# Row scores two banks behind the key scores, and another order of SyncE's transfers, in an attention pipeline

**Trace summary.** How to read it: one execution, slowest core, us unless ns; L and a number is a source line. 1 busy time by engine, 2 the same in 40 slices (tenths; PEclk the granted TensorE clock), 3 DMA queues, 4 the chain that set the end, 5 groups by cost and what they waited for, 6 DMA issues and landing times. The chain is left out here.

```text
span 3650.2 us, 73793 instructions
## 1 busy us (share of the span) xinstructions
PE 2989.8 (82%) x27030; PEld 2629.9 (72%) x27030; DVE 1954.2 (54%) x4983; ACT 1331.6 (36%) x2996; POOL 957.4 (26%) x1645
## 2 busy tenths in 40 slices
PE   4789888988888878499997377878787777869999
PEld 3677777777777767499997266666566666659999
DVE  3666666666666557533332455656565655444443
ACT  1333333434334421233332144444344444423333
POOL 3323323333233237400001332333232333100000
PEclk8899999999999965599999688989898888889999
DMA  4565665656656443211211455556565656411111
GB/s 114 129 138 128 139 143 122 146 134 137 148 124 139 95 147 109 84 57 57 60 53 54 96 112 119 120 121 123 113 126 111 131 114 126 85 55 53 45 52 39
DMA packets 323505, 383.31 MB, mean 105 GB/s; under 512 B 57346, under 2 KB 293282, under 8 KB 310914
## 3 DMA queue, kind: packets, MB, share of 16 engines
q1 hardware_dynamic: 308738, 358.08, 42.5%
q0 software_dynamic: 9472, 19.38, 1.9%
q10 hardware_dynamic: 4992, 1.82, 0.2%
HBM read 247.55 MB, written 129.76 MB: 103 GB/s over the span
## 5 line engine op out<-in xcount | busy, mean ns | idle before, releaser
L643 DVE TENSOR_REDUCE a_mx<-a_ps_b 128x2 f32<-128x394 f32 (+1 forms) x1024 | 573.3, 565 | 550.4 <-PE a_ps_b L729 541.0
L724 PE MATMUL a_ps_b<-a_KT,a_QT 96*128 96x197 bf16 (+1 forms) x3072 | 375.8, 233 | 348.6 <-DMA a_KT<-scratch 339.6
L453 ACT ACTIVATE a_probs<-a_ps_c 128x394 f32<-128x394 f32 (+1 forms) x1024 | 501.1, 504 | 434.3 <-PE a_ps_c L729 356.4
L724 PEld LDWEIGHTS a_ps_b<-a_KT,a_QT 96*128 96x128 bf16 (+1 forms) x3072 | 247.3, 110 | 401.2 <-DMA a_KT<-scratch 355.7
L769 PE MATMUL a_ps_work<-a_xs,a_wqk 128*96 128x394 f32 x1280 | 366.1, 427 | 46.9 <-DVE a_rest L625 27.8
L724 PE MATMUL a_ps_c<-a_QT,a_KT 99*128 99x197 bf16 (+1 forms) x3072 | 375.1, 233 | 3.3 <-DMA a_QT<-a_mT 1.9
L769 PEld LDWEIGHTS a_ps_work<-a_xs,a_wqk 128*96 128x96 f32 x1280 | 239.3, 203 | 114.7 <-DVE a_rest L625 55.1
L729 PE MATMUL a_ps_b<-a_mask_q,a_ident_b 128*128 128x256 bf16 (+1 forms) x1024 | 315.3, 308 | 0.0
L729 PE MATMUL a_ps_c<-a_mask_k,a_ident_b 128*128 128x256 bf16 (+1 forms) x1024 | 309.7, 302 | 0.0
L724 PEld LDWEIGHTS a_ps_c<-a_QT,a_KT 99*128 99x128 bf16 (+1 forms) x3072 | 211.8, 109 | 100.3 <-issue 59.9
L395 POOL TENSOR_TENSOR a_parts<-a_rest,a_parts 96x788 bf16<-96x788 f32 x128 | 204.8, 1600 | 186.3 <-ACT a_parts L477 186.1
(11 more groups left out here) (182 smaller groups left out, 5722.8 us busy)
## 6 DMA issues: line engine op xcount, KB each, us to landing
scratch<-a_parts SPq DMA_DIRECT2D x384, 147.8 KB, 4.1
a_QT<-scratch SPq DMA_DIRECT2D x384, 147.8 KB, 4.7
a_KT<-scratch SPq DMA_DIRECT2D x384, 147.8 KB, 3.7
a_patches<-in_patches SPq DMA_DIRECT2D x99, 480.0 KB, 4.2
h_attn<-a_y SPq DMA_DIRECT2D x128, 96.0 KB
e_x<-sorted_x SPq DMA_DIRECT2D x37, 288.0 KB, 2.8
sorted_y<-e_y SPq DMA_DIRECT2D x37, 288.0 KB, 2.2
f_h<-h_attn SPq DMA_DIRECT2D x33, 288.0 KB, 3.0
```

Of the source, the lines that this page charges most:

```text
L453: nc.scalar.activation(dst[:, heads[0]:heads[0] + n], ps_c[k % 2][0:size, 0:n * width].rearrange("p (h q) -> p h q", h=n), ACT.Exp, scale= ...
L643: nc.vector.tensor_reduce(mx[0:size, g, t, heads[0]:heads[0] + n], ps_b[k % 2][0:size, 0:n * width].rearrange("p (h q) -> p h q", h=n), AX ...
L724: mm(bank[0:l1 - l0, n * width:(n + 1) * width], left[0:depth, hd, at + l0:at + l1], right[0:depth, hd, at + r0:at + r1], start=(n == 0), ...
```

**Starting point.**

- median of three runs: 3655.77 us (3652.24 to 3657.53)
- the profiled execution, its own time: 3652.06 us
- its span: 3650.2 us
- PE / PEld busy: 2989.8 (82%) / 2629.9 (72%) us
- DVE / ACT / POOL busy: 1954.2 (54%) / 1331.6 (36%) / 957.4 (26%) us
- DMA, mean over the span: 105 GB/s

**Reference program.**

```python
h = tokens(x)                                   # (64, 197, 192)
h = h + attn0(layernorm(h))                     # with rotation of Q and K
h = h + experts(layernorm(h))
h = h + attn1(layernorm(h))                     # without rotation
h = h + ffn(layernorm(h))

def attn(x):
    Q, K, V = rope(x @ Wq.T), rope(x @ Wk.T), x @ Wv.T      # rope in attn0 only
    scores = einsum('bthd,bshd->bhts', Qh, Kh) / 4, masked above the diagonal
    return einsum('bhts,bshd->bthd', softmax(scores), Vh) @ Wo.T
```

**Modification.** The row scores, and with them VectorE's maxima, run two banks later: in slot u of a step the core takes row bank u - 2 of stage M's pair, and in slots 0 and 1 the last two banks of the pair that has moved on to stage O. SyncE does its four `keep` calls near the end of its step and takes the writes and reads of the parts in another order. Calls on GpSimd, ScalarE, VectorE and TensorE around the maxima and the tiles are moved by one or two slots. No operation is added or removed.

```diff
+        LATER = 2
...
                 next_tile(0)
                 residuals(v)
-                keep(tile_at(s, 0))
+                write(i, 0, HI)
                 next_tile(1)
-                write(i, 0, HI)
                 write(i, 0, MID)
                 stack(i, 0, HI)
                 write(i, 1, HI)
+                write(i, 0, LO)
                 stack(i, 0, MID)
-                keep(tile_at(s, 1))
-                write(i, 0, LO)
                 stack(i, 1, HI)
-                next_tile(2)
                 write(i, 1, MID)
                 stack(i, 0, LO)
+                write(i, 1, LO)
+                stack(i, 1, MID)
+                stack(i, 1, LO)
+                next_tile(2)
                 store(v, 0)
-                stack(i, 1, MID)
-                write(i, 1, LO)
                 next_tile(3)
-                keep(tile_at(s, 2))
-                stack(i, 1, LO)
+                for n in range(4):
+                    keep(tile_at(s, n))
                 store(v, 1)
-                keep(tile_at(s, 3))
...
+                third_part(i, 1)
                 maxima(m, 0)
-                third_part(i, 1)
...
-                maximum(m, 0)
+                def largest(u):
+                    maximum(*((o, NK - LATER + u) if u < LATER else (m, u - LATER)))
+                largest(0)
                 rotate(i, 0)
-                maximum(m, 1)
+                largest(1)
...
-                def both(k):
-                    key_scores(o, k)
-                    row_scores(m, k)
+                def both(u):
+                    key_scores(o, u)
+                    row_scores(*((o, NK - LATER + u) if u < LATER else (m, u - LATER)))
                 both(0)
                 project_qk(i, 0)
                 both(1)
...
                 both(4)
-                transpose_maxima(o, 1)
                 project_qk(i, 3)
                 both(5)
+                transpose_maxima(o, 1)
                 weigh_values(v, 1)
...
-                both(11)
+                both(12)
                 transpose_maxima(m, 0)
-                both(12)
                 transpose_outputs(o, 0)
```

More of the change, by code:

```diff
@@ L529, in _ @@
                 first_part_of(i, 2)
-                maxima(o, 1)
                 first_part(i, 0)
@@ L534, in _ @@
                 exponentials(o, 5)
+                maxima(o, 1)
+                second_part(i, 0)
                 outputs(v, 1)
-                second_part(i, 0)
                 exponentials(o, 6)
+                first_part(i, 1)
                 exponentials(o, 7)
-                first_part(i, 1)
                 first_part_of_tile(tile_at(s, 0))
@@ L544, in _ @@
                 normalized(v, 1)
+                exponentials(o, 10)
                 value(i, 0)
-                exponentials(o, 10)
                 outputs(o, 0)
+                exponentials(o, 11)
                 first_part_of_tile(tile_at(s, 1))
-                exponentials(o, 11)
+                exponentials(o, 12)
                 maxima(m, 0)
-                exponentials(o, 12)
                 exponentials(o, 13)
-                first_part_of_tile(tile_at(s, 2))
                 exponentials(o, 14)
                 normalized(o, 0)
+                first_part_of_tile(tile_at(s, 2))
                 value(i, 1)
@@ L669, in _ @@
                 i, m, o, v = (pair(s, stage) for stage in (PR, M, O, Y))
-                maximum(m, 0)
+                def largest(u):
+                    maximum(*((o, NK - LATER + u) if u < LATER else (m, u - LATER)))
+                largest(0)
                 rotate(i, 0)
-                maximum(m, 1)
+                largest(1)
                 rotate(i, 1)
-                maximum(m, 2)
+                largest(2)
                 statistics(tile_at(s, 0))
-                maximum(m, 3)
+                largest(3)
                 rotate(i, 2)
-                maximum(m, 4)
+                largest(4)
                 rotate(i, 3)
                 normalize(tile_at(s, 0))
-                maximum(m, 5)
+                largest(5)
                 without_first(i, 0)
-                maximum(m, 6)
+                largest(6)
                 statistics(tile_at(s, 1))
+                largest(7)
                 divide(v, 1)
-                maximum(m, 7)
                 without_first(i, 1)
                 second_part_of_tile(tile_at(s, 0))
-                maximum(m, 8)
+                largest(8)
                 residual(v, 0)
                 normalize(tile_at(s, 1))
-                maximum(m, 9)
-                maximum(m, 10)
+                largest(9)
+                largest(10)
+                largest(11)
+                second_part_of_tile(tile_at(s, 1))
                 statistics(tile_at(s, 2))
-                maximum(m, 11)
-                second_part_of_tile(tile_at(s, 1))
+                largest(12)
                 normalize(tile_at(s, 2))
-                maximum(m, 12)
+                largest(13)
                 divide(o, 0)
-                maximum(m, 13)
+                largest(14)
                 residual(v, 1)
+                largest(15)
                 second_part_of_tile(tile_at(s, 2))
-                maximum(m, 14)
                 statistics(tile_at(s, 3))
-                maximum(m, 15)
                 normalize(tile_at(s, 3))
@@ L886, in _ @@
                 transpose_normalized(v, 1)
+                both(10)
                 project_v(i, 0)
-                both(10)
+                weigh_values(o, 0)
+                both(11)
                 embedding(tile_at(s, 2))
-                weigh_values(o, 0)
                 transpose_tile(tile_at(s, 1), i)
-                both(11)
+                both(12)
                 transpose_maxima(m, 0)
-                both(12)
                 transpose_outputs(o, 0)
@@ L897, in _ @@
                 project_output(v, 1)
-                transpose_tile(tile_at(s, 2), i)
                 both(14)
                 transpose_normalized(o, 0)
+                transpose_tile(tile_at(s, 2), i)
                 project_v(i, 1)
```

**After the run.** Faster: a run takes 7.2% less time than it did.

The changed kernel takes 3395.3 us (median of four runs, 3392.41 to 3398.56) against 3656.65 us for the kernel before, timed beside it: a ratio of 0.9282, 95% interval 0.9271 to 0.9294. It was profiled in a run of 3394.47 us with a span of 3392.6 us; the mean granted clock of TensorE rose from 0.891 to 0.929.

A forecast was written before the change was run, and what follows sets the result against it. TensorE was taken to set the pace of both attentions; 3655 - 340 (wait for reads) - 60 (slow matmuls) + 65 (new waits) = 3320 us, stated as 3330 us for some late reads, range 3250 to 3440.

The forecast's parts named there:

- Both sides of the wait: TensorE's first-row-score wait: last read 3 to 4 us earlier, 5 us more work ahead, so nearly all 340 us goes.
- The clock behind the wait: TensorE's projection matmuls behind the stall, 1.99 us against 1.13 us later: 1 us a step saved, some 60 us.
- The new waits: On TensorE: VectorE and transfers have less slack in shorter steps, maxima arrive later; 1 us a step, 65 us allowed.
- The way to slower: End of SyncE's step: tile-row stores delay next step's first writes; wait 7 us a step, time near 3765 us; slower: 0.04.

**Why the prediction was right, and what it sized wrongly.**

The main cause of the gain is the one that was forecast: TensorE's wait at a pair's first row score, for the last read of K from DRAM, is nearly gone. It was 339.6 us of 3650 and is 8.2 us. The account closes with the two traces. The span fell by 257.6 us; the wait for reads gave 331 us, TensorE's busy time fell by 51 us (2989.8 to 2938.4), and its other waits grew by 125 us (idle time less the wait for reads: 320.8 before, 446.0 after): 331 + 51 - 125 = 257.

*Both sides of the wait.* The prediction reckoned 8 to 9 us of help (3 to 4 from SyncE's new list, 5 from the row scores two banks later) against 5.3 us a step and concluded that nearly all would go. It did, but the halves overlap. With SyncE's new list alone put into the kernel before, the wait fell to 170.5 us and the kernel took 3448.6 us; with the delay of the row scores alone, and the calls moved around it, it fell to 19.1 us and the kernel took 3413.2 us; together 3395.3 us. In ratios the gains are 5.9%, 6.8% and 7.2%, not their sum: the same wait can be taken away once, and the delay and its moved calls bring three new waits (below), which SyncE's list doesn't. The average of 5.3 us a step hid one attention with 3.5 us (112.5 us in 32 pairs) and another with 7.1 (227.0 us). In the second, SyncE's list alone took 2.5 us a step off (to 146.7 us), less than the 3 to 4 forecast, and the delay with its moved calls 6.8 (to 9.1 us), more than the 5. Of these 6.8 some 1.7 us may be no gain: there two new waits for VectorE, for the division and for the remainder of a tile, 54 us more than before in 32 steps, stand ahead of the first row score too and give the reads time. What the delay would cover without them no run shows.

Which half is worth having depends on the attention. From the first row score to the last key score of the profiled runs, the first attention took 1220.6 us before, 1101.0 with SyncE's list alone and 1119.7 with the whole change, so there the delay and its moved calls cost more than they gave; the second took 1142.6, 1065.4 and 988.3 us.

*The clock behind the wait.* The prediction gave 60 us for matmuls that run slowly after the stall. Behind the stall of 6.62 us the granted clock was 0.50, that is 1.2 GHz, from 2527.0 to 2529.2 us, and the projection there took 1.99 us; after the change a step's first projection takes 1.14 us. The projections' busy time fell by 58 us (366.1 to 308.0), and that of TensorE by 51. This term was about right, as a net. The new waits take some of it back: behind a wait of 1.12 us for VectorE's division (a_ON), ten matmuls of V's projection that took 1.24 us one image before took 1.62, and the granted clock of 2322.2 to 2326.0 us was 0.58. With three VectorE calls moved and that wait gone, TensorE's busy time fell by another 51 us, and the clock of the second attention rose from 0.95 to 0.98.

*The new waits.* This is the term that was mis-sized: 65 us allowed, 125 us measured, and it accounts for 60 of the 65 us between the 3330 us forecast and the 3395 us measured. Three waits make 102 us of it: for the remainder of a tile (a_xs, 4.4 to 45.2 us), for the division (a_ON, 0.4 to 34.1) and for a bank that VectorE has to empty of the tile's rows (a_h, 0 to 27.7). The reasons given fail for these three: shorter steps with less slack don't make them, as two runs below show, and the maxima don't reach TensorE late (it waits 1.2 us for them in all). They come with the changed order of calls, and go with three calls of VectorE's list. A wait for one maximum holds back what stands behind it there: VectorE's timeline in the first attention after the change (idle time and releaser in brackets) shows it.

```profile
638.89 0.57 DVE L642 TENSOR_REDUCE a_mx<-a_ps_b 128x2 f32<-128x394 f32 x1 [2.01 <-PE a_ps_b L730]
639.37 0.20 DVE L605 TENSOR_TENSOR a_xs<-a_ps_work,a_xs 128x52 fp32r<-128x52 f32 x1
639.59 0.22 DVE L607 TENSOR_TENSOR a_xs<-a_ps_work,a_xs 64x52 fp32r<-64x52 f32 x1
639.82 0.24 DVE L605 TENSOR_TENSOR a_xs<-a_ps_work,a_xs 128x76 fp32r<-128x76 f32 x1
640.07 0.24 DVE L607 TENSOR_TENSOR a_xs<-a_ps_work,a_xs 64x76 fp32r<-64x76 f32 x1
```

And TensorE at that time:

```profile
640.37 1.13 PE L770 MATMUL a_ps_work<-a_xs,a_wqk 128*96 128x394 f32 x5 [0.84 <-DVE a_xs L607]
```

VectorE stands idle for 2.01 us at the step's last maximum, because TensorE has not yet made that bank of scores; the third tile's remainder (a_xs) comes behind it in the list, and TensorE's first projection of the next step then waits 0.84 us for the remainder. Taking that call ahead of the maximum, and the division and the statistics one or two places earlier, took the waits for a_xs and a_ON to 4.7 and 0.4 us and the one for a_h away, and brought 3261.9 us, 133 us less than the change as made. Nor are the three merely what the old stall had covered: in the kernel before with the order of all its calls kept and the reads freed from their writes they were 4.9, 0.4 and 0 us. With SyncE's list alone the stall was all but gone in the first attention too (23.8 us), and there they were 2.9, 0.2 and 0 us, where the change as made has 24.7, 1.2 and 27.7.

The rest of the 125 us is the balance of smaller waits. The one for the rotated product (a_rq) went from 12.8 to 29.0 us; it is 24.7 us with SyncE's list alone and 25.2 with the reads freed, so most of its growth did only come to light. The one for the remainder of Q and K (a_rest) went from 27.8 to 43.1 us only where the calls were moved, and stayed at 43.6 with the three calls taken forward; its cause is open.

The Trainium skill, page "Perfetto Trace Analysis", section "Optimization Strategy", says that the same gap repeating on the engine that should be saturated can mean too little SBUF or PSUM for the next tile. Here it was not that: TensorE's gap of some 5 us a step went with no buffer added, by order alone.

*The way to slower* was a delay of the next step's writes behind the tile stores at the end of SyncE's list. It didn't happen: SyncE's wait for a tile's rows ahead of storing them was 96.4 us in 500 us of the second attention before, and 0.8 us in such a stretch after, so at the end of the step the rows are ready:

```profile
SPq L269 <- DVE a_h L585: 96.4, 14, 7.5
```

```profile
SPq L270 <- DVE a_h L584: 0.8, 1, 0.8
```

Open: what the whole kernel would take with no wait for transfers at all and the lists of before; the run that was to show it traded the wait for another. The delay was not run apart from the moved calls of the other engines, nor the three calls taken forward without SyncE's new list, and which of the three calls gives how much is not shown.

**What to carry to other kernels.**

A wait that returns once a step between a producer and a consumer can be taken away by putting the consumer later in its engine's list as well as by making the producer earlier; work out for each stage which of the two suffices alone, for their gains don't add, and a half that isn't needed can still cost time (here 19 us in the first attention). When calls are moved by a slot or two, look on every engine with a fixed list for what now stands behind a call that waits: a call whose input is ready should stand ahead of one whose input comes from the engine that will need its result. Here that was worth 133 us, half of the 261 us that the change itself gave.

**What the runs showed of the hardware.**

Starting the same reads sooner made other transfers late. In a run of the kernel before in which a pair reads the parts of the pair before it, so that no read waits for its own pair's write, the write of a part, as the DMA view of a 500 us stretch of the second attention gives it (KB each, median us from issue to landing), took 6.6 us (second row) where the kernel before shows 4.0 (first row):

```profile
scratch<-a_parts SPq DMA_DIRECT2D x84, 147.8 KB, 4.0
```

```profile
scratch<-a_parts SPq DMA_DIRECT2D x93, 147.8 KB, 6.6
```

A transfer of 13.9 KB issued by ScalarE (the negated maxima, on their way into QT) was late as well: sent at 2319.20, it released TensorE at 2327.17.

```profile
2319.20 0.74 ACTq L489 DMA_DIRECT2D a_QT<-a_mT  x1
```

```profile
2327.17 0.34 PE L725 MATMUL a_ps_c<-a_QT,a_KT 99*128 99x197 bf16 x2 [2.21 <-DMA a_QT<-a_mT]
```

It isn't the mean rate: that stretch moved 134 GB/s, and the changed kernel with three VectorE calls taken forward moved 150 GB/s in such a stretch, with the write landing after 5.0 us and a wait for ScalarE's transfer of 2.9 us in the whole kernel. The Trainium skill, page "DMA: Bandwidth & Descriptors", section "Issuing engines are not separate DMA queues", says that transfers started by ScalarE, SyncE or GpSimd run on the same 16 DMA engines and interleave; the 83.3 us that TensorE waited in all for ScalarE's small transfers, 1.9 in the kernel before, agree with it.
